# Node table stored as two transfers, attention values made before the softmax, and rows of the last edge stage gathered in the stage ahead

## The diff under test

The diff has three parts, here cut to their core. `move_rows`, which stood before, issues two transfers, partitions 0 to 111 and 112 to 124.

The node table:

```diff
-sp.dma_start(scratch.node_map.rearrange("(p n) w -> p (n w)", p=TILE), ident_map[:].rearrange("p n w -> p (n w)")).then_inc(early.written, 16)
+move_rows(sp, scratch.node_map.rearrange("(p n) w -> p (n w)", p=TILE), ident_map[:].rearrange("p n w -> p (n w)"), early.written)
```

```diff
+    EARLY = C if l else 10
+        psE = bank[6:8]
 # TensorE
 def value(k):
+    if EARLY <= k < EARLY + 2:
+        pe.wait_ge(m.qs, made(LAST))
+    ps = (psE if k < EARLY else psV)[k % 2]
     pe.wait_ge(ew_loaded[k % U], 16 * (k // U + 1))
     pe.wait_ge(m.vs, made(k - 2))
-    pe.matmul(psV[k % 2][:, 0:CH], w.Wv[:, l], hs[:, k], start=True, stop=False)
-    pe.matmul(psV[k % 2][:, 0:CH], w.We[:, l], ew[:, k % U], start=False, stop=True).then_inc(m.v, 1)
+    pe.matmul(ps[:, 0:CH], w.Wv[:, l], hs[:, k], start=True, stop=False)
+    pe.matmul(ps[:, 0:CH], w.We[:, l], ew[:, k % U], start=False, stop=True).then_inc(m.v, 1)
 def skip(k):
-    pe.wait_ge(m.dx, made(k - 2))
-    pe.wait_ge(m.sig, made(k - 2))
-    pe.matmul(psX[k % 2][:, 0:CH], w.Wskip[:, l], hd[:, k], start=True, stop=True)
+    if k < 2:
+        pe.wait_ge(m.vs, made(EARLY - 1))
+    pe.wait_ge(m.gx, made(k - 2))
+    pe.matmul(psX[k % 2][:, 0:CH], w.Wskip[:, l], hd[:, k], start=True, stop=k >= EARLY)
 def gate(k):
     pe.matmul(psZ[k % 2][:, 0:CH], w.gate_out[:, l], o[:, k % 2], start=False, stop=True).then_inc(m.gated, 1)
+    if k < EARLY:
+        pe.matmul(psX[k % 2][:, 0:CH], w.minus[:], o[:, k % 2], start=False, stop=True).then_inc(m.xo, 1)
-steps(C, [(0, turn)] * l + [(l, query_key), (l + 1, score)])
-steps(C, [(0, value), (0, spread), (1, skip), (1, gate)])
+if l == 1:
+    steps(C, [(0, turn), (1, query_key), (2, score), (1, value)])
+else:
+    steps(C, [(0, query_key), (1, score)])
+    steps(EARLY, [(0, value)])
+steps(C, [(0, late_value), (0, spread), (1, skip), (1, gate)])
 # ScalarE
 def value(k):
     act.wait_ge(m.v, made(k))
+    act.activation(hs[:, k], psE[k % 2][:, 0:CH], ACT.Identity, bias=w.bv[:, l:l + 1]).then_inc(m.vs, 1)
 # VectorE
-dve.tensor_tensor(pv[:, s], psB[s][:, 0:CH], vs[:, s], ALU.mult).then_inc(m.pv, 1)
+dve.tensor_tensor(pv[:, s], psB[s][:, 0:CH], hs[:, k] if k < EARLY else vs[:, s], ALU.mult).then_inc(m.pv, 1)
 def combine(k):
+    if k < EARLY:
+        dve.wait_ge(m.sig, made(k))
+        dve.wait_ge(m.xo, made(k))
+        dve.scalar_tensor_tensor(out=dx[:, s], in0=psX[s][:, 0:CH], scalar=w.bskip[:, l:l + 1], in1=sig[:, s],
+                                 op0=ALU.add, op1=ALU.mult).then_inc(m.gx, 1)
+    else:
         dve.scalar_tensor_tensor(out=dx[:, s], in0=psX[s][:, 0:CH], scalar=w.bskip[:, l:l + 1], in1=o[:, s],
                                  op0=ALU.add, op1=ALU.subtract).then_inc(m.dx, 1)
         ...
         dve.tensor_tensor(dx[:, s], sig[:, s], dx[:, s], ALU.mult).then_inc(m.gx, 1)
     dve.tensor_tensor(dx[:, s], dx[:, s], o[:, s], ALU.add).then_inc(m.y, 1)
```

```diff
 # the last dense stage
+def load_ahead(t, q, r):
+    if t < AHEAD_CHUNKS:
+        sp.dma_start(ahead.si[:, t], index_slot(scratch.src_row, t * CH)).then_inc(ahead.idx_loaded[t], 16)
 ...
+for k in range(AHEAD_CHUNKS):
+    move_rows(sp, ahead.x[:, k, 0:TILES].rearrange("p j f -> p (j f)"), rows_of(scratch.x1, NODES + k * CH), ahead.x_loaded[k])
 ...
+# GpSimd, behind its last addition, once all rows are stored
+for k in range(AHEAD_CHUNKS):
+    pool.wait_ge(ahead.idx_loaded[k], 16)
+    gather(pool, ph.seen, ahead.x[:, k, TILES:2 * TILES], scratch.x1, ahead.si[:, k], ahead.moved[k])
 # the last edge stage
+    U, X = 4, 2 * AHEAD_CHUNKS
 def fetch(k, q, r):
+    if k < AHEAD_CHUNKS:
+        return
-    pool.wait_ge(m.xn, made(k - U))
-    gather(pool, ph.seen, x[:, q, TILES:N2], scratch.x1, si[:, q], moved[q])
+    pool.wait_ge(m.xn, made(k - X))
+    gather(pool, ph.seen, x_of(k)[:, TILES:N2], scratch.x1, si_of(k), moved[k % X])
-unrolled(ECHUNK, U, [(0, fetch), (7, place)])
+unrolled(ECHUNK, U, [(0, fetch), (12, place)])
-unrolled(ECHUNK, U, [(0, load), (1, load_attr), (2, load_run), (5, load_ends)])
+unrolled(ECHUNK, U, [(0, load), (4, load_attr), (4, load_run), (9, load_ends)])
```

More of the change, by code:

```diff
@@ L34 @@
 NOWHERE = 1 << 20
+AHEAD_CHUNKS = 4
 AHEAD = 20
@@ L246, in first_layer_in @@
         gate_step, products_made, ends_made = ph.count("gate_step"), ph.count("products_made"), ph.count("ends_made")
-        LOADED, LATER, GATE_STEPS = 16 * 9, 16 * 20, 4 * LAYERS + 4
+        LOADED, LATER, GATE_STEPS = 16 * 9, 16 * 20, 4 * LAYERS + 5
         psT, psW, psX, psZ = ([ph.ps(f"{n}{s}") for s in range(2)] for n in ("psT", "psW", "psX", "psZ"))
@@ L344, in store_tables @@
                         sp.wait_ge(map_made, 1)
-                        sp.dma_start(scratch.node_map.rearrange("(p n) w -> p (n w)", p=TILE), ident_map[:].rearrange("p n w -> p (n w)")).then_inc(early.written, 16)
+                        move_rows(sp, scratch.node_map.rearrange("(p n) w -> p (n w)", p=TILE), ident_map[:].rearrange("p n w -> p (n w)"), early.written)
                 steps(chunks, [(-6, load_index), (0, load), (0, load_weights), (0, store_tables), (3, store_x), (11, load_flags), (17, store_h), (20, store_y)])
                 sp.wait_ge(later_loaded, LATER)
-                sp.wait_ge(early.written, 32)
+                sp.wait_ge(early.written, 48)
                 for s in range(2):
@@ L428, in make_gates @@
                         next_gate(dve.tensor_scalar(gate_x[:, l], ones[:], gate_cols[:, l, 1:2], None, ALU.mult))
+                    next_gate(dve.tensor_scalar(w.minus[:], w.ident[:], -1.0, None, ALU.mult))
                     dve.wait_ge(products_made, 1)
@@ L521, in _ @@
                 last.then_inc(products_made, 1)
-                pe.wait_ge(gate_step, 4 * LAYERS + 1)
+                pe.wait_ge(gate_step, 4 * LAYERS + 2)
                 for l in range(LAYERS):
@@ L598, in make_h1 @@
                     elif k // U == MAP0:
-                        act.wait_ge(early.written, 32)
+                        act.wait_ge(early.written, 48)
                     act.activation(h1_of(k), psW[k % 2][:, 0:CH], ACT.Relu, bias=w.b_in[:, 0:1]).then_inc(m.h1, 1)
@@ L866, in _, with dense_last @@
                 unrolled(NCHUNK, U, [(2, skip), (2, turn), (5, edges(turn_edges))])
-def dense_last(nc, a, w, scratch, out):
+def dense_last(nc, a, w, scratch, out, ahead):
     U = 8
@@ L1006, in _ @@
                 unrolled(NCHUNK, U, [(0, add_h2), (5, add_bias)])
+                for s in range(2):
+                    pool.wait_ge(e_stored[s], 16 + 32 * len(range(s, ECHUNK, 2)))
+                for q in range(U // 2):
+                    for sems in (x1_stored, x1_stored2):
+                        pool.wait_ge(sems[q], 16 + 16 * len(range(q, NCHUNK // 2, U // 2)))
+                for k in range(AHEAD_CHUNKS):
+                    pool.wait_ge(ahead.idx_loaded[k], 16)
+                    gather(pool, ph.seen, ahead.x[:, k, TILES:2 * TILES], scratch.x1, ahead.si[:, k], ahead.moved[k])
             @block.vector
@@ L1180, in attention @@
         psQ, psK, psS, psT = bank[0:2], bank[2:4], bank[4], bank[5]
-        psV, psB = bank[0:2], bank[2:4]
+        psV, psB, psE = bank[0:2], bank[2:4], bank[6:8]
         psX, psZ = [bank[4], bank[6]], [bank[5], bank[7]]
@@ L1191, in attention @@
         hd_stored, yd_stored = ph.count("hd_stored"), ph.count("yd_stored")
-        names = "xT hs qk qs kj prod score weight spread v vs pv o xz gated sig dx gx y yn ystats"
+        names = "xT hs qk qs kj prod score weight spread v vs pv o xz gated xo sig dx gx y yn ystats"
         m = Group(**{n: ph.stage(n + "_made") for n in names.split()})
@@ L1230, in load_cont, with late_weight, late_cont @@
                     sp.dma_start(run_cont[:, q], cont_window(scratch, k * CH)).then_inc(cont_loaded[q], 16)
+                def late_weight(k):
+                    if k >= EARLY:
+                        load_weight(k)
+                def late_cont(k):
+                    if k >= U:
+                        load_cont(k)
                 def store_yd(k):
@@ L1234, in store_yd @@
                     sp.dma_start(cols_of(scratch.ydT, k * CH), yd[:, k]).then_inc(yd_stored, 16)
-                steps(C, [(0, load_index), (0, load_weights_wide)] + [(0, store_hd)] * l)
+                steps(C, [(0, load_index), (0, load_weights_wide)] + [(0, store_hd), (0, load_weight)] * l)
+                if l == 0:
+                    steps(U, [(0, load_weight)])
+                    steps(U, [(0, load_cont)])
+                    for k in range(U, EARLY):
+                        load_weight(k)
                 if l == 1:
@@ L1239, in _ @@
                     sp.dma_start(scratch.rcnt.rearrange("o (c e) -> (o c) e", e=CH), bwd[0:C]).then_inc(rcnt_stored, 16)
-                steps(C, [(0, load_weight), (0, load_cont)] + [(4, store_yd)] * l)
+                steps(C, [(0, load_cont), (4, store_yd)] if l else [(0, late_weight), (0, late_cont)])
                 for q in range(U):
@@ L1268, in value, with late_value, spread @@
```

(106 more changed lines are left out.)

2 lines of the change are left out of this document (1 added, 1 removed).

## What the kernel has to compute

```
h = relu(layernorm(x)); h = relu(h @ W_in + b_in)
for l in range(2):                                  # attention over the edges
    q, k, v = h@Wq + bq, h@Wk + bk, h@Wv + bv
    e = edge_weight @ We
    a = softmax over the edges of one dst of sum(q[dst] * (k[src] + e)) / sqrt(32)   # 4 heads
    out = segment_sum((v[src] + e) * a, dst)
    x_r = h @ Wskip + bskip
    beta = sigmoid(concat(out, x_r, out - x_r) @ Wbeta)
    h = relu(batchnorm(beta * x_r + (1 - beta) * out)) + h
x = x + h; h = relu(layernorm(x))
m = relu(concat(h[src], edge_attr) @ W1a + b1a) @ W1b + b1b
agg = segment_mean(m, dst)
return x + relu(concat(h, agg, u) @ W2a + b2a) @ W2b + b2b
```

## Where the time went without the edit

| what | value |
|---|---|
| median of three runs | 2328.08 us |
| the profiled execution's own time | 2327.06 us |
| span in the profile | 2325.3 us |
| TensorE (PE) busy | 1934.4 us, 83% |
| VectorE (DVE) busy | 1667.2 us, 72% |
| ScalarE (ACT) busy | 1313.6 us, 56% |
| GpSimd (POOL) busy | 1183.4 us, 51% |
| mean granted TensorE clock | 0.936 of full |

### One profiled run, no edit

The page is one execution under the profiler, slowest core; times in us unless marked ns, Lnnn a source line. Parts: engine busy times, 40 slices in busy tenths (PEclk is TensorE's granted clock), DMA queues, the critical chain, the costliest instruction groups (busy, mean ns, idle before and its releaser), DMA issues. The chain is left out here.

```text
span 2325.3 us, 32089 instructions
## 1 busy us (share of the span) xinstructions
PE 1934.4 (83%) x7514; PEld 1098.4 (47%) x7514; DVE 1667.2 (72%) x3527; ACT 1313.6 (56%) x2509; POOL 1183.4 (51%) x919
## 2 busy tenths in 40 slices
PE   3699999988896898885565895799999996699887
PEld 2344444443332444443232332577777775355554
DVE  6599999967898999996234897677777773454543
ACT  3578888852222777774222222677777773565552
POOL 7456656428830433333885000545555552688885
PEclk9899999999898999998778897799999998899999
DMA  6678888744223999997343224999999994443441
GB/s 174 203 246 254 259 255 256 233 141 91 37 48 107 336 362 368 363 366 273 107 117 91 62 89 123 286 307 317 318 316 314 320 313 134 116 120 108 118 121 27
DMA packets 289511, 476.31 MB, mean 205 GB/s; under 512 B 85787, under 2 KB 162472, under 8 KB 289199
## 3 DMA queue, kind: packets, MB, share of 16 engines
q1 hardware_dynamic: 239100, 441.09, 59.8%
q0 software_dynamic: 46400, 33.03, 7.0%
q10 hardware_dynamic: 3824, 0.13, 0.1%
HBM read 272.11 MB, written 202.60 MB: 204 GB/s over the span
## 5 line engine op out<-in xcount | busy, mean ns | idle before, releaser
L388 POOL DMA_INDIRECT first_x<-in_x,first_index x200 | 261.2, 1306 | 174.9 <-ACT first_xn L581 88.3
L999 POOL TENSOR_TENSOR last_xh<-last_xin,last_hin 125x512 f32<-125x512 f32 x100 | 127.2, 1273 | 222.1 <-DMA last_xin<-in_x 222.1
L783 POOL DMA_INDIRECT second_entry<-node_map,second_si x100 | 129.2, 1292 | 198.2 <-DVE second_src_row L798 170.2
L1074 PE MATMUL last_psH<-last_g,W2a 128*128 128x500 f32 x400 | 189.9, 598 | 25.5 <-DVE last_hid L1036 25.4
L1083 PE MATMUL last_psO<-W2b,last_hid 128*125 128x128 f32 x1600 | 190.9, 273 | 0.0
L1083 PEld LDWEIGHTS last_psO<-W2b,last_hid 128*125 128x125 f32 x1600 | 182.5, 188 | 0.9 <-issue 0.9
L1117 POOL DMA_INDIRECT elast_x<-x_rows,elast_si x100 | 129.9, 1299 | 75.0 <-issue 61.3
L202 ACT ACTIVATE last_xn<-last_x,last_nb,last_rstd 125x128 f32<-125x128 f32 x400 | 163.9, 487 | 0.4 <-DVE last_nb L1030 0.4
L1125 POOL DMA_INDIRECT out<-elast_o,elast_ends x100 | 135.2, 1352 | 45.6 <-issue 45.0
L541 PE MATMUL first_psW<-first_h,W_in 128*128 128x500 f32 x300 | 153.5, 594 | 0.0
L1117 POOL DMA_INDIRECT att_rows<-h_rows,att_idx x100 | 130.3, 1303 | 35.7 <-issue 28.4
(11 more groups left out here) (278 smaller groups left out, 5067.1 us busy)
## 6 DMA issues: line engine op xcount, KB each, us to landing
hT<-first_h SPq DMA_DIRECT2D x100, 250.0 KB
yT<-first_y SPq DMA_DIRECT2D x100, 250.0 KB
second_yin<-yT SPq DMA_DIRECT2D x50, 500.0 KB
second_hin<-hT SPq DMA_DIRECT2D x50, 500.0 KB
yT<-second_y SPq DMA_DIRECT2D x50, 500.0 KB
last_yin<-yT SPq DMA_DIRECT2D x50, 500.0 KB
first_x<-in_x SPq DMA_DIRECT2D x100, 224.0 KB
h_rows<-second_rows SPq DMA_DIRECT2D x50, 448.0 KB
```

The costliest lines, as they stand in the source:

```text
L388: pool.indirect_dma_start(x[:, to % X, j], None, a["x"], bass.IndirectOffsetOnAxis(index[:, end, r % 2, j:j + 1], 0), bounds_check=NODES - ...
L783: pool.indirect_dma_start(entry[:, q], None, scratch.node_map, bass.IndirectOffsetOnAxis(si[:, q], 0), bounds_check=NODES - 1, oob_is_err= ...
L999: pool.tensor_tensor(xh[:, q % 4], xin[:, q], hin[:, q], ALU.add).then_inc(m.xh, 1)
L1074: last = pe.matmul(psH[h][:, 0:CH], w.W2a[:, 0, h * 128:(h + 1) * 128], g[:, q % 2], start=True, stop=True)
```

## Forecast, written ahead of the run

Limits: rows waiting behind the node table's store, VectorE in attention's second pass, GpSimd's issue in the last stage. Sum: 2328 - 18 - 27 - 25 = 2258 us, range 2238 to 2286.

## On the chip

New time over old: 0.968, so faster.

The changed kernel takes 2253.01 us, the median of four runs (2250.59 to 2257.61), against 2328.09 us before (four runs, 2321.58 to 2333.74). The ratio is 0.968 with a 95% interval of 0.965 to 0.971: 75 us faster.

What follows compares the result with a forecast made beforehand.

Steps and rivals of the forecast that it cites:

- The last stage: Last edge stage: GpSimd issues nearly all the time; sixteen of 100 gathers moved ahead of the barrier save 25 us.
- The term's other reading: Last edge stage: TensorE starts late, 8.6 of 30 us, and is 97% busy afterwards.
- The barrier held by the early gathers: Last dense stage: early gathers hold its barrier, +25 us, part of the strongest way to a slower kernel (2347 us; slower 0.03).
- The second pass of attention: Both attentions: VectorE sets the pace and loses one operation per chunk, 0.82 us; 35 chunks give 28.7 us.
- values fit into attention 0's softmax: Attention 0: values move into the softmax, where TensorE idles; with attention 1's score loop, 1 to 2 us taken off.
- Attention 1's score loop: Attention 1: values move into the loop that GpSimd's gathers pace; with attention 0's softmax, 1 to 2 us taken off.
- The node table: First dense stage: rows wait behind a store not using all engines; splitting it frees most of 25.4 us, counted as 18.

## Looking back

### Why the prediction was right in its sum and not in its terms

The forecast was 2258 us; 2253 us were measured. The sum met by luck: terms that were too large and terms that were too small or left out cancelled.

**The main cause of the measured outcome is the last edge stage: 31.6 of 69.5 us in the profiles.** GpSimd's list of indirect DMAs paces it at 13.1 to 13.3 us a chunk, where TensorE can do a chunk in 11.4 us. Sixteen of the 200 now run ahead of the stage, and the list fell from 325.1 to 297.7 us (0.30 us of issue counted for each); a ring of 8 chunks with later scatters keeps GpSimd's waits at 27.4 us, 31.0 before. Each alone won less. With the early gathers in a ring of 4 the list was as short (299.6 us), but GpSimd waited 8.4 us longer for a place in the ring, and the stage gained 17.1 us. With the ring and the later scatters alone the list stayed at 324.0 us, GpSimd waited 7.8 us less, and the stage gained 9.4 us. For TensorE the gain shows as an earlier start, its first transposes 7.6 us after the stage's start and not 24.7, and as a longer stretch at 11.4 us a chunk.

- *The last stage, forecast 25 us (12 of earlier start, the rest of fewer gaps through the ring).* The mechanism held and the size was too small: 16.7 us of start and 14.2 us of pace. That sixteen gathers moved out free 25 us of GpSimd's time is what the list shows (25.5 us with the early gathers alone). What the term left out is the ring's own part: it was taken only as the way in which the freed time is seen, but the freed time was won in full only with it, and alone it took 9.4 us off the stage. The term's other reading, that TensorE was 97% busy after its start, was of the first 100 us alone; from the seventh chunk on it waited for GpSimd, 13.3 us a chunk against 11.4.
- *The barrier held by the early gathers, named as the danger.* It did not happen: GpSimd's last early gather ended at 1918.0 us, ahead of the barrier. Eight loads of the early rows behind the last store are new there; the last x1 and the next stage's start lie 40.3 us apart, not 37.6, so they cost 2.7 us and not 25.
- *The second pass of attention, forecast 0.82 us a chunk.* In attention 1 the total fits: from the first weighted product to the next stage it took 125.2 us after and 145.6 before, 20.4 us for 25 chunks, 0.82 us each. That it fits so closely is luck: the steady distance fell by 0.76 us, from 5.60 to 4.84, which is 19 us, and the rest came at the start and the end of the pass. VectorE still set the pace, as forecast.
- *The step that failed: values fit into attention 0's softmax, because TensorE idles there.* The softmax has room for some values but not for ten. The exponential started 2.9 us late, since ScalarE had four values and a table load ahead of it, and TensorE was still making values when the weights were ready, so the first spread came 6.3 us after the weights' start and not 0.7. The second pass itself was 10.5 us shorter (136.0, not 146.5 us, from the first product on), and 2.2 us were left, no more than the unchanged stage differs by between profiles. With five values and only two of them ahead of the exponential both delays vanished (0.03 and 0.8 us) and the stage was 3.5 us shorter than with ten, although five chunks lost the shorter form. TensorE's clock had its part in the second delay: while the values ran, the granted clock was 1.00 (2.4 GHz) from 556 to 568 us and 0.50 (1.2 GHz) from 570 to 584 us, and a pair of passes took 2.03 us, not 1.10. At 1.00 the values followed each other at 2.06 us; at that pace ten of them, begun at 555.8 us, would have ended at about 576.4 us, ahead of the weights at 577.25 (an estimate from these rows). So the 6.3 us come from ten values at the lower clock: with five the clock was at 0.50 from 564 to 581 us too, and the first spread was not late. No run shows ten at the higher clock. Before the change it was also at 0.50 where the second pass began (589 to 596 us), after TensorE had been nearly idle; here it fell while TensorE was busy without a gap. The Trainium skill, page "ScalarE activation tables: per-element evaluation and per-set limits", section "What a function is on this engine", puts two functions of different sets one table load of 1283 ns apart; the 1.28 us in this trace agree.
- *Attention 1's score loop, 1 to 2 us taken off.* The loop with its 25 values and its softmax took 2.3 us longer (195.3, not 193.0 us up to the weights). This was sized well; TensorE's waits for gathered rows in that stretch fell from 77.4 to 45.4 us, so the values ran where it had waited.
- *The node table, forecast 18 of 25.4 us.* The mechanism held, and the size was 14.1 us. The step that was off: the split store was taken to leave almost no wait. It is still 3.2 MB, and VectorE waits 9.3 us for rows while the DMA engines are 92% busy, where it had waited 23.9 us with them 57% busy. No other part of the change bears on that stage: five kernels with the store in one transfer took 502.6 to 503.8 us for it, two with the split 489.4 and 489.3 us.
- *A term that was left out: the last dense stage, 5.2 us shorter in the profile.* It is limited by its transfers (a DMA share of 1.04 and of 1.03). The shared buffers of the early gathers push its buffers higher in SBUF; with unused space of the same size and no other change the kernel was 0.5% faster (0.995, 0.992 to 0.999) and this stage moved 320, not 310 GB/s. How much of the changed kernel's gain that is stays open: up to the last x1 (VectorE's last block of new node rows) its stage was 7.9 us shorter in the one profile, while kernels with only the last stage's part of the change, or one half of it, were 12.5 to 18.7 us shorter.

So the sum: 14.1 + 20.2 + 31.6 = 65.9 us for terms forecast at 70, and 5.2 - 1.6 us from dense stages that the forecast held still.

### What to carry to other kernels

Where one engine's issue list paces a stage, ask two questions apart: what can be done before the stage starts, and how far the rings let that engine run ahead; here each alone won 17.1 and 9.4 us, and both together 31.6 us. Work moved into an idle gap still stands in the lists of the engines that the gap's own chain needs next, so count its time there, with table loads and at the clock that the trace shows, and move only what fits. A total that meets its forecast says little before each stage has been compared.

### What the runs showed of the hardware

An indirect DMA of 125 rows of 512 bytes took GpSimd 1.27 us at the median and 0.30 us of issue, and with some longer ones they followed each other at 1.65 us in the mean, so that eight to a chunk paced the last stage at about 13.2 us a chunk before the change. A stage whose transfers have no rest moved 320 and not 310 GB/s when its buffers lay 16,448 bytes higher in SBUF, with the same instructions; the cause is open. And TensorE's granted clock fell from 1.00 to 0.50 in the middle of gapless work, during the ten values of attention 0 (TensorE busy 12.00 of 12.00 us at 1.00, then 14.00 of 14.00 us at 0.50).
